# Dropping an engine's wait on its own previous instruction at many places

### Which function is being tuned?

```python
xn = _layernorm(x)                                   # x: 16 x 2048 x 1024
# attention, 16 heads of 64:
scores = q @ k^T + q @ R^T + u @ k^T + v @ R^T       # R: sin/cos of relative positions
s = (softmax(scores) @ vv) @ Wo.T + bo
# mixture of experts, top 2 of 8, softmax weights:
h = relu(einsum('td,edf->etf', xs, W1) + b1)         # D 1024, F 4096
out = sum over the 2 picked experts of weight * (h @ W2 + b2)
x = x + s * silu(out)
```

### What does the change do?

A second helper, `opf`, gives the instruction its count but not the wait on its own engine. The calls named below change from `op` to `opf`; all waits on other engines stay, and so do the waits of an engine on itself everywhere else (the chains of the layer norm and of the rotation, for example).

```diff
+    def opf(self, eng, make):
+        s = self.selfsync[eng]
+        s.n += 1
+        self.q[eng].append(lambda E, _m=make, _h=s.h: _m(E).then_inc(_h, 1))
+        return s.n
...
-                                p.op("scalar", lambda E, _jt=jt, _c=coff, _gp=gp:
-                                     E.activation(vaug[_gp][0][:, _jt * 65:_jt * 65 + 64],
-                                                  psC_[:, _c + _gp * 128:_c + _gp * 128 + 64], AF.Copy), A)
+                                p.opf("scalar", lambda E, _jt=jt, _c=coff, _gp=gp:
+                                      E.activation(vaug[_gp][0][:, _jt * 65:_jt * 65 + 64],
+                                                   psC_[:, _c + _gp * 128:_c + _gp * 128 + 64], AF.Copy))
...
-                            a_e_l[jt] = p.op("scalar", lambda E, _eb=eb, _sl=sl:
-                                             E.activation(_eb[:], _sl[:], AF.Exp, bias=cst[:, 1:2]), A)
+                            a_e_l[jt] = p.opf("scalar", lambda E, _eb=eb, _sl=sl:
+                                              E.activation(_eb[:], _sl[:], AF.Exp, bias=cst[:, 1:2]))
```

More of the change, by code:

```diff
@@ L273, in ln_gate_batch @@
                     p.wait("scalar", V, vst)
-                    al = p.op("scalar", lambda E: E.activation(cols[:, 6:7], cols[:, 1:2], AF.Ln, bias=cst[:, 0:1], scale=1.0), A)
+                    al = p.opf("scalar", lambda E: E.activation(cols[:, 6:7], cols[:, 1:2], AF.Ln, bias=cst[:, 0:1], scale=1.0))
                     last[("lnA",)] = al
@@ L300, in ln_gate_batch @@
                                 p.wait("scalar", P, pe_tr)
-                                a_ev = p.op("scalar", lambda E, _dt=dt, _tt=tt, _ps=psT[k4]:
-                                            E.activation(xnT[:, _dt * S + _tt * 128: _dt * S + (_tt + 1) * 128],
-                                                         _ps, AF.Copy), A)
+                                a_ev = p.opf("scalar", lambda E, _dt=dt, _tt=tt, _ps=psT[k4]:
+                                             E.activation(xnT[:, _dt * S + _tt * 128: _dt * S + (_tt + 1) * 128],
+                                                          _ps, AF.Copy))
                                 last[("psT", k4)] = (A, a_ev)
@@ L306, in ln_gate_batch @@
                                 p.wait("vector", P, pe_tr)
-                                v_ev = p.op("vector", lambda E, _dt=dt, _b=buf, _ps=psT[k4]:
-                                            E.tensor_copy(loT_t[_b][:, _dt * 128:(_dt + 1) * 128], _ps), V)
+                                v_ev = p.opf("vector", lambda E, _dt=dt, _b=buf, _ps=psT[k4]:
+                                             E.tensor_copy(loT_t[_b][:, _dt * 128:(_dt + 1) * 128], _ps))
                                 last[("psT", k4)] = (V, v_ev)
@@ L345, in ln_gate_batch @@
                     p.wait("scalar", V, vg2)
-                    p.op("scalar", lambda E: E.activation(g_w2[:], g_d[:], AF.Sigmoid, bias=0.0, scale=1.0), A)
-                    ag = p.op("scalar", lambda E: E.activation(g_r[:], g_d[:], AF.Sigmoid, bias=0.0, scale=-1.0), A)
+                    p.opf("scalar", lambda E: E.activation(g_w2[:], g_d[:], AF.Sigmoid, bias=0.0, scale=1.0))
+                    ag = p.opf("scalar", lambda E: E.activation(g_r[:], g_d[:], AF.Sigmoid, bias=0.0, scale=-1.0))
                     p.wait("vector", A, ag)
@@ L357, in ln_gate_batch @@
                     p.wait("scalar", P, peW)
-                    aW = p.op("scalar", lambda E, _tt=tt:
-                              E.activation(wgt_b[:, _tt * 128: (_tt + 1) * 128], psW, AF.Copy), A)
+                    aW = p.opf("scalar", lambda E, _tt=tt:
+                               E.activation(wgt_b[:, _tt * 128: (_tt + 1) * 128], psW, AF.Copy))
                     last["psW"] = aW
@@ L395, in emit_pend @@
                 p.wait("vector", P, pe_b)
[L396 to L399, removed]
+                v_cb = p.opf("vector", lambda E, _pc=t_psc, _par=t_par, _hh=t_head // 2, _tig=t_ig, _ro=64 * (t_head % 2):
+                             E.tensor_tensor(
+                                 ctx_buf[_ro:_ro + 64, _hh * S + _tig * 1024:_hh * S + (_tig + 1) * 1024],
+                                 ctx_stage[_par][:], _pc[0:64, :], ALU.mult))
                 last[("ps_c", t_par)] = (v_cb, t_acs)
@@ L441, in attention_batch @@
                         p.wait("scalar", P, pe_k)
-                        a_k = p.op("scalar", lambda E, _ic=ic, _ph=half:
-                                   E.activation(Kbuf[0][0:64, _ic * 512:(_ic + 1) * 512],
-                                                psA_[0:64, _ph * 512:(_ph + 1) * 512], AF.Copy), A)
+                        a_k = p.opf("scalar", lambda E, _ic=ic, _ph=half:
+                                    E.activation(Kbuf[0][0:64, _ic * 512:(_ic + 1) * 512],
+                                                 psA_[0:64, _ph * 512:(_ph + 1) * 512], AF.Copy))
                         p.wait("vector", P, pe_k)
-                        v_k = p.op("vector", lambda E, _ic=ic, _ph=half:
-                                   E.tensor_copy(Kbuf[1][0:64, _ic * 512:(_ic + 1) * 512],
-                                                 psA_[64:128, _ph * 512:(_ph + 1) * 512]), V)
+                        v_k = p.opf("vector", lambda E, _ic=ic, _ph=half:
+                                    E.tensor_copy(Kbuf[1][0:64, _ic * 512:(_ic + 1) * 512],
+                                                  psA_[64:128, _ph * 512:(_ph + 1) * 512]))
                         last[("psKA", half)] = (a_k, v_k)
@@ L477, in attention_batch @@
                             p.wait("scalar", V, last[("q_sb",)])
-                        a_q = p.op("scalar", lambda E, _ph=half: E.activation(
-                            q_sb[:], psB_[:, _ph * 512:(_ph + 1) * 512], AF.Copy), A)
+                        a_q = p.opf("scalar", lambda E, _ph=half: E.activation(
+                            q_sb[:], psB_[:, _ph * 512:(_ph + 1) * 512], AF.Copy))
                         p.wait("vector", P, pe_q)
@@ L529, in attention_batch @@
                             for gp in range(2):
-                                p.op("scalar", lambda E, _jt=jt, _c=coff, _gp=gp:
-                                     E.activation(vaug[_gp][0][:, _jt * 65:_jt * 65 + 64],
-                                                  psC_[:, _c + _gp * 128:_c + _gp * 128 + 64], AF.Copy), A)
-                                a_v = p.op("scalar", lambda E, _jt=jt, _c=coff, _gp=gp:
-                                           E.activation(vaug[_gp][1][:, _jt * 65:_jt * 65 + 64],
-                                                        psC_[:, _c + _gp * 128 + 64:_c + _gp * 128 + 128], AF.Copy), A)
+                                p.opf("scalar", lambda E, _jt=jt, _c=coff, _gp=gp:
+                                      E.activation(vaug[_gp][0][:, _jt * 65:_jt * 65 + 64],
+                                                   psC_[:, _c + _gp * 128:_c + _gp * 128 + 64], AF.Copy))
+                                a_v = p.opf("scalar", lambda E, _jt=jt, _c=coff, _gp=gp:
+                                            E.activation(vaug[_gp][1][:, _jt * 65:_jt * 65 + 64],
+                                                         psC_[:, _c + _gp * 128 + 64:_c + _gp * 128 + 128], AF.Copy))
                             last[("psCv", half)] = a_v
@@ L607, in attention_batch @@
                         p.wait("vector", P, pe_c)
-                        v_r = p.op("vector", lambda E, _pc=ps_c, _par=par:
-                                   E.reciprocal(rec_row[_par][:], _pc[64:65, :]), V)
+                        v_r = p.opf("vector", lambda E, _pc=ps_c, _par=par:
+                                    E.reciprocal(rec_row[_par][:], _pc[64:65, :]))
                         p.wait("scalar", P, pe_c)
@@ L612, in attention_batch @@
                             p.wait("scalar", V, last[("ctxst", par)])
-                        a_cs = p.op("scalar", lambda E, _pc=ps_c, _par=par:
-                                    E.activation(ctx_stage[_par][:], _pc[0:64, :], AF.Copy), A)
+                        a_cs = p.opf("scalar", lambda E, _pc=ps_c, _par=par:
+                                     E.activation(ctx_stage[_par][:], _pc[0:64, :], AF.Copy))
                         last[("pend",)] = (ps_c, par, v_r, a_cs, head, ig)
@@ L749, in build @@
                         p.wait("scalar", P, pe_i)
-                        a_i = p.op("scalar", lambda E, _dmt=dmt, _tc=tc, _ps=ps, _sl=sl:
-                                   E.activation(acc[:, _dmt * T + _tc * 512:_dmt * T + (_tc + 1) * 512],
-                                                _ps[:, _sl:_sl + 512], AF.Copy), A)
+                        a_i = p.opf("scalar", lambda E, _dmt=dmt, _tc=tc, _ps=ps, _sl=sl:
+                                    E.activation(acc[:, _dmt * T + _tc * 512:_dmt * T + (_tc + 1) * 512],
+                                                 _ps[:, _sl:_sl + 512], AF.Copy))
```

(32 more changed lines are left out.)

### What does the profiler show before the change?

One profiled execution on the slowest core, in us unless ns is written; L12 is line 12 of the kernel. 1 busy time (PEld: TensorE's weight loads), 2 busy tenths in 40 slices (PEclk: granted clock), 3 DMA queues, 4 the chain that ended last, 5 costly groups with the idle time before them and its releaser, 6 DMA issues.

```text
span 10481.9 us, 121713 instructions; the slowest of 8 cores (10462.8 to 10481.9 us)
## 1 busy us (share of the span) xinstructions
PE 8930.9 (85%) x40476; PEld 3946.3 (38%) x41248; DVE 3478.4 (33%) x4945; ACT 3103.8 (30%) x4394; POOL 75.5 (1%) x95
## 2 busy tenths in 40 slices
PE   1566662566668999999999999999999999999995
PEld 1222221222223444444444444444444444444443
DVE  3434444443442322323223233232323223232233
ACT  2465552466543122121221211212121221212211
POOL 0000000000000000000000000000000000000000
PEclk9988885798898999999999999999999999999997
DMA  2100001100003232222222222322222322222215
GB/s 59 27 3 1 1 9 39 25 3 1 1 13 73 54 71 53 57 53 57 57 66 55 53 57 53 69 57 53 57 53 54 71 53 57 53 57 57 67 39 169
DMA packets 381223, 498.50 MB, mean 48 GB/s; under 512 B 10416, under 2 KB 297264, under 8 KB 380616
## 3 DMA queue, kind: packets, MB, share of 16 engines
q1 hardware_dynamic: 299776, 335.85, 10.4%
q0 software_dynamic: 80848, 154.82, 9.4%
HBM read 603.31 MB, written 33.62 MB: 61 GB/s over the span
## 4 chain that ended last, share of the span: by engine, by line
PE 73%; ACT 13%; DVE 8%; issue 4%; DMA 1%; another core or an unknown queue 1%; ACTq 0%; DVEq 0%; SPq 0%; POOLq 0%
PE psH L785 34%; PE psO L831 34%; ACT exp L589 10%; DVE rope L487 1%; DVE rec_row L609 1%; PE psA L433 1%; DMA xo_t<-x 1%; PE psC L593 1%; PE psD L593 1%; PE psA L633 1%; ACT vaug L531 0%; ACT vaug L534 0%; PE psA L298 0%; ACT ctx_stage L614 0%
## 5 line engine op out<-in xcount | busy, mean ns | idle before, releaser
L785 PE MATMUL psH<-xn_tc,W1q 128*128 128x512 bf16 x16040 | 3571.1, 380 | 20.4 <-ACT w_sb L874 2.3
L831 PE MATMUL psO<-h_w,W2q 128*128 128x512 bf16 x16072 | 3555.0, 379 | 16.4
L801 ACT ACTIVATE h_sb<-psH,b_c 128x512 bf16<-128x512 f32 x2048 | 1407.4, 687 | 5462.4 <-PE psH L785 5367.2
L785 PEld LDWEIGHTS psH<-xn_tc,W1q 128*128 128x128 bf16 x16384 | 1607.4, 98 | 1950.2 <-issue 30.7
L831 PEld LDWEIGHTS psO<-h_w,W2q 128*128 128x128 bf16 x16384 | 1603.1, 98 | 1933.1
L841 DVE TENSOR_TENSOR acc<-acc,psO 128x1024 bf16<-128x1024 bf16 x1024 | 1250.9, 1222 | 2089.9 <-PE psO L831 2084.7
L805 DVE TENSOR_TENSOR h_w<-h_sb,w_sb 128x512 bf16<-128x512 bf16 x2048 | 870.9, 425 | 2986.8 <-ACT h_sb L801 2985.1
L589 ACT ACTIVATE exp<-psA,cst 128x1024 bf16<-128x1024 f32 x512 | 570.6, 1114 | 181.6 <-PE psA L566 111.9
L589 ACT ACTIVATE exp<-psB,cst 128x1024 bf16<-128x1024 f32 x512 | 570.4, 1114 | 56.2 <-PE psB L566 7.6
L593 PE MATMUL psC<-exp,vaug 128*65 128x512 bf16 x1024 | 317.1, 392 | 158.9 <-ACT exp L589 158.8
L566 PE MATMUL psA<-Qbuf,Kbuf 128*128 128x512 bf16 x960 | 302.0, 392 | 173.0 <-DVE Qbuf L498 154.6
(11 more groups left out here) (110 smaller groups left out, 2467.0 us busy)
## 6 DMA issues: line engine op xcount, KB each, us to landing
xn_tc<-xnT_scr SPq DMA_DIRECT2D x256, 1024.0 KB, 5.4
W1q<-w POOLq DMA_DIRECT2D x32, 2048.0 KB, 17.9
W2q<-w POOLq DMA_DIRECT2D x32, 2048.0 KB, 32.9
xt<-x SPq DMA_DIRECT2D x32, 512.0 KB, 3.6
xo_t<-x SPq DMA_DIRECT2D x32, 512.0 KB, 12.4
out<-out_t SPq DMA_DIRECT2D x32, 512.0 KB, 12.5
xnT_scr<-xnT POOLq DMA_DIRECT2D x2, 4096.0 KB, 17.3
sT_scr<-Qbuf SPq DMA_DIRECT2D x16, 512.0 KB, 4.0
```

The costliest lines, as they stand in the source:

```text
L785: E.matmul(_ps[:, _sub * 512:(_sub + 1) * 512], _W[:, _dt * 1024 + _ft * 128:_dt * 1024 + (_ft + 1) * 128], _xb[:, _dt * 512:(_dt + 1) * 512],
L801: E.activation(_hb[:], _ps[:, _sub * 512:(_sub + 1) * 512], AF.Relu, bias=_bb[:, _fq * 8 + _ft:_fq * 8 + _ft + 1]), A)
L831: E.matmul(_ps[:, _sub * 512:(_sub + 1) * 512], _W[:, _ft * D + _dmt * 128:_ft * D + (_dmt + 1) * 128], _hw[:, _ft * 512:(_ft + 1) * 512], ...
```

### How long did it take before?

| | before |
|---|---|
| time, median of 3 runs | 11192.71 us (11104.36 to 11949.6) |
| the profiled execution's own time | 10483.8 us |
| its span, slowest core | 10481.9 us |
| busy: TensorE (PE), VectorE (DVE), ScalarE (ACT) | 85%, 33%, 30% |
| chain that ended last: PE, ACT, DVE | 73%, 13%, 8% |

### Did it help?

New time over old: 0.9782, so faster.

The kernel became faster: the ratio of the times is 0.9782, with a 95% interval of 0.9728 to 0.9837, so whether the gain is more or less than 2% is not settled by it. The kernel before took 10483.8 us in its profiled execution, with all cores at a granted clock of 0.946 to 0.948, and in six of seven later executions the four cores of one die took 10,458 to 10,479 us. The kernel after took 10352.73 us in its profiled execution, at 0.947 to 0.949. That pair gives 10352.73/10483.8 = 0.9875, or 131 us, and this is the size that the traces explain.

A forecast was written before the change was run, and what follows sets the result against it. The prediction took TensorE to bound the experts and V tiles, and a ring through psB the exps. Savings of 15 us (exps), 32 (V projection) and 8 (layer norm, sigmoids) sum to 55, giving 11,138 us, range 11,000 to 11,210.

The forecast's parts named there:

- The experts bring nothing: Experts' stage: TensorE busy 6,805 of 6,850 us, so the waits removed there stand off the path and count nothing.
- The exps are bound by a ring, not by ScalarE: Attention: exp, V matmuls, next scores, next exp in psB take 2.49 us; 0.03 us saved on each of 512 turns, 15 us.
- The rival that counted them: Attention: each exp comes after 1.11 us, saving 138 us instead of 15, time 11,015 us; no chance of its own given.
- The ring still gives 1.245 us an exp: Attention, 1,024 exps: with the wait gone, half of the 2.49 us psB turn still sets the time per exp.
- the mechanism: V projection: without waits around four ScalarE copies, TensorE bounds each key tile; 0.25 us on 128 tiles, 32 us.
- Layer norm, gate and K projection: Layer norm's transposes and the sigmoids: some 8 us saved; the K projection got no term.
- The other side that I named: Experts' stage: denser TensorE work in attention lowers granted clock 2%, costing 137 us, time 11,275 us; no chance of its own.

### Why was the prediction right in direction and too small in size?

The change leaves out, at 1,024 exps, 512 V copies and many smaller places, an engine's wait for its own previous instruction (a self-wait). I forecast 55 us less, from 11,193 to 11,138; it brought 131 us between the profiled executions (10483.8 to 10352.73), and a measured ratio of 0.9782. My range, 11,000 to 11,210 us, went down to 1.7% less time: the 1.25% of the profiled pair lies in it, the 2.2% of the ratio does not. Whether the gain is within 2%, to which I gave a chance of 0.90, is open by the ratio's interval, 0.9728 to 0.9837.

**The main cause** is two stages in which ScalarE stands between two pieces of TensorE's work. With the wait left out at the exps alone, the attention blocks fell from 1442.9 to 1382.5 us; with it left out at the V copies alone, the V projection fell from 275.9 to 233.0. These are 103 of the 131 us. Each wait cost in two ways: its own instruction had to be issued after the wait for TensorE and ahead of the ScalarE operation, and it kept that operation from starting before the last one had ended.

**The experts bring nothing: right.** 7,200 us of the span belong to a stage where TensorE is always busy; it took 7199.7 us before and 7199.2 after, although its pairs of Relu now take 1.26 us instead of 1.47. Over 5,000 of the waits removed stood there.

**The exps are bound by a ring, not by ScalarE: right for the steady part.** Exp, V matmuls, next scores into the same buffer, next exp takes 2.49 us without any self-wait that holds it up, so I did not count the 0.135 us of idle time per exp (138 us in all). The rival that counted them is wrong: a pair still takes 2.43 us after the change, and the idle time has gathered in front of one exp of each pair, 0.32 us with TensorE as its releaser. The gain of the ring is the issue of one wait instruction. I put it at 0.03 us; the trace has ScalarE's wait instructions 0.055 us apart (before the change at 1003.532, 1003.587 and 1003.642 us, the exp at 1003.705), and the ring fell by 0.057. Two runs show that it is the issue and not the hold: with a wait kept that had long been passed, the ring was 2.49 us again, and with all self-waits kept but another wait of the exp taken out, it was 2.43. That part is worth 19 to 20 us by these two runs; I had put it at 15.

**"The ring still gives 1.245 us an exp" is the step that failed**, because I applied it to all 1,024 exps. They come in 64 blocks of 16, and where a block starts, ends or is broken into, the ring does not set the pace. With the wait that had long been passed, which lets instructions overlap but leaves the ring at 2.49 us, the blocks took 1403.2 us instead of 1442.9: 39.7 us that I had not counted. The starts of the exps show where they lie. The step from a block's first exp to its second is 1.00 us instead of 1.21, since both find their scores waiting: 13 us over the 64 blocks. The step from a block's last exp to the next block's first, with the copy of the context in it, is 2.97 us instead of 3.16: 9 us. In the middle of a block TensorE puts in two matmuls for the block before, and the pair of exps there takes 2.53 us instead of 2.68: 9 us. Another 9 us came in the four steps behind the second exp, which I cannot assign. In the steady steps that are left it was 0.2 us: there the ring gave what I had said. (These add up to 41 us, counted between exps; the 39.7 are counted between matmuls.)

**V projection: the mechanism was right, the size too small.** I had TensorE bound the tile with 1.03 us instead of 1.28 and counted 0.25 us on 128 tiles, 32 us; it was 46.0 us, 0.36 a tile. The 1.03 us were the busy span of eight matmuls, with the last one's run to its end of 0.27 us in it, and the next tile's matmuls enter before that end: after the change 28 of them in a row take 3.42 us, or (3.42 - 0.27)/27 = 0.117 us each and 0.93 us for eight, and tiles came 0.97 and 0.87 us apart. I had also taken only the 0.09 us of idle time behind each copy for the price of the wait, while copies of 0.23 us now start 0.11 us apart.

**Layer norm, gate and K projection: too small.** I counted 8 us for the first two, and they gave 21.1; the K projection, which I left out, gave 11.3. With the wait kept at every place, but long passed, they gained only 9.6 and 2.0 us, which points to the issue of the wait instructions for the rest; the places were not tried one by one.

**The clock did not fall in the experts' stage.** The other side that I named was a lower granted clock there; it is 1.00 in both traces. It fell in the output projection, which gave back 11.8 us (174.0 to 185.8). From the first matmul to the last, its two passes took 72.1 and 70.9 us before, at a mean granted clock of 0.91 and 0.95, and 76.4 and 75.5 after, at 0.85 and 0.87, which is 8.9 of the 11.8 us. Granted clock is the mean over a stretch, parts of which ran at the lower of TensorE's two levels, 1.2 GHz. Why that part grew stays open. It does not go with the change as a whole: with the wait left out at the exps alone, one pass had 0.85 and took 75.4 us, the other 0.94 and 70.8.

### What carries over to other kernels?

A wait of an in-order engine on itself is to be judged by what stands next to it. Where the operation waits longer for another engine anyway, as the steady exps do, the self-wait holds nothing up, but a wait instruction that stands behind the late one still has to be issued (0.055 us each, here in every turn of the exp's ring). A wait that another one implies, such as the exp's second wait on TensorE, could be left out for about the same gain (19.9 us). Before a ring's time is applied to all turns, count how many of them lie at the edges of a block or beside other work of the ring's engines, where the engine's own pace decides.

### What did the runs show of the hardware?

Two ScalarE operations without a wait between them overlap: exps of 1.11 us started 1.01 us after one another (993.61 and 994.62), and V copies of 0.23 us started 0.10 to 0.12 us apart. I had expected only the idle time between them to go. The Trainium skill, page "ScalarE: Activation LUTs", section "What ACT_TABLE_LOAD costs", says that back-to-back ACTIVATEs overlap by about 93 ns; the 0.10 us of the exps agree with it, and the copies overlap by 0.10 to 0.13 us. In this profile the overlap shows as a busy time that falls (3103.8 to 2873.4 us) while the number of instructions stays and an exp still takes 1.11 us.
